# Combining two results of a graph layer: node halves in partition halves, paired transposes, row-half products

**Trace summary.** One profiled execution on the slowest core, in us unless ns is written; L12 is line 12 of the kernel. 1 busy time (PEld: TensorE's weight loads), 2 busy tenths in 40 slices (PEclk: granted clock), 3 DMA queues, 4 the chain that ended last, 5 costly groups with the idle time before them and its releaser, 6 DMA issues. The chain is left out here.

```text
span 3408.3 us, 57748 instructions
## 1 busy us (share of the span) xinstructions
PE 2807.4 (82%) x14868; PEld 1465.5 (43%) x14868; DVE 2520.8 (74%) x4284; ACT 2389.1 (70%) x2995; POOL 1979.7 (58%) x1052
## 2 busy tenths in 40 slices
PE   7884666666686699999999999999997886895995
PEld 5561111111143455555555555555554453553553
DVE  4357999999924778888888888888885898334666
ACT  1335888888822688888888888888885775223765
POOL 1006999999901477777777777777774001003655
PEclk9566999999955799999999999999999998895998
DMA  4105778777700499999999999999997000000000
GB/s 151 32 19 135 208 206 206 207 208 205 208 25 16 82 180 184 184 184 184 185 185 184 184 184 184 184 184 185 184 184 128 1 0 27 1 1 16 9 1 25
DMA packets 1142304, 431.27 MB, mean 127 GB/s; under 512 B 1104416, under 2 KB 1105504, under 8 KB 1141088
## 3 DMA queue, kind: packets, MB, share of 16 engines
q1 hardware_dynamic: 1142240, 430.47, 59.6%
HBM read 153.48 MB, written 6.29 MB: 47 GB/s over the span
## 5 line engine op out<-in xcount | busy, mean ns | idle before, releaser
L1281 POOL TENSOR_TENSOR Ln<-Z,Hn 128x1024 f16<-128x1024 f32 x512 | 1093.1, 2135 | 342.1 <-ACT Hn L1441 339.7
L1490 DVE CUSTOM_DVE_ANT_0 Z<-psS,neg 128x1024 f32<-128x1024 f32 x512 | 625.2, 1221 | 170.5 <-PE psS L1326 145.6
L1431 ACT ACTIVATE Z<-Z,nb,TS 128x1024 f32<-128x1024 f32 x512 | 630.5, 1231 | 121.8 <-DVE nb L1500 120.0
L802 POOL TENSOR_TENSOR X<-elu,cc 128x1024 f32<-128x1024 f32 x256 | 612.0, 2429 | 41.8 <-DVE elu L864 17.3
L1441 ACT ACTIVATE Hn<-Z 128x1024 f16<-128x1024 f32 x512 | 541.1, 1057 | 53.5 <-ACT Z L1431 40.2
L1326 PE MATMUL psS<-XT,GT 128*128 (+1 forms) x2048 | 528.9, 381 | 3.7 <-DVE mx L1490 1.5
L1342 PE MATMUL psAtt<-EH,XP 128*128 128x512 f16 x1024 | 392.0, 383 | 48.5 <-DMA EL<-Ln 46.1
L1343 PE MATMUL psAtt<-EL,XP 128*128 128x512 f16 x1024 | 391.6, 382 | 0.0
L885 ACT ACTIVATE elu<-v,aggP 128x1024 f32<-128x1024 f32 x256 | 294.2, 1149 | 93.3 <-DVE v L856 83.9
L819 PE MATMUL psB<-BS,SEL 128*128 (+1 forms) x512 | 163.3, 402 | 237.3 <-DVE v L856 219.5
L856 DVE SCALAR_TENSOR_TENSOR v<-hT,aggP,psB 128x1024 f32<-128x1024 f32 x256 | 325.6, 1272 | 26.2 <-PE psB L819 26.0
(11 more groups left out here) (325 smaller groups left out, 4950.9 us busy)
## 6 DMA issues: line engine op xcount, KB each, us to landing
cc<-coef_rows SPq DMA_DIRECT2D x512, 256.0 KB, 4.1
EH<-Hn SPq DMA_TRANSPOSE x512, 3.3
EL<-Ln SPq DMA_TRANSPOSE x512, 3.3
adjT<-in_adjT SPq DMA_DIRECT2D x4, 1024.0 KB, 15.3
adjn<-in_adj SPq DMA_DIRECT2D x8, 512.0 KB, 4.0
xTi<-in_xT SPq DMA_DIRECT2D x4, 512.0 KB, 8.0
adjT<-adjH SPq DMA_DIRECT2D x1, 2048.0 KB
xT_batch<-in_xT SPq DMA_DIRECT2D x8, 256.0 KB, 3.7
```

The source lines that it names most:

```text
L802: pool.tensor_tensor(out=y[:, k, :], in0=el[:, k, :], in1=cc[:, k, :], op=ALU.mult)\
L1281: pool.tensor_tensor(out=Ln[:, r, :], in0=Z[:, r, :], in1=Hn[:, r, :], op=ALU.subtract)\
L1431: act.activation(Z[:, r, :], Z[:, r, :], ACT.Exp, bias=nb[:, r:r + 1], scale=TS[q][:, 0:1], accum_out=rs[q][:, t:t + 1]).then_inc(S["exps" ...
L1490: dve.tensor_tensor_reduce(out=Z[:, r, :], in0=psS[t % 2][:, :], in1=neg[:, t, :], scale=1.0, scalar=LOWEST, op0=ALU.add, op1=ALU.max, acc ...
```

**Old kernel.**

- time, median of 3: 3408.39 us
- the profiled execution's own time, and its span: 3410.1 us, 3408.3 us
- TensorE busy: 2807.4 us, 82%
- VectorE (DVE) busy: 2520.8 us, 74%
- ScalarE (ACT) busy: 2389.1 us, 70%
- GpSimd (POOL) busy: 1979.7 us, 58%
- stage of the combination: from 946.9 us (load of X) to 1090.2 us (end of the last addition to X)
- last instruction of the edge stage's sum copies before it: about 947 us

**Task.**

```python
def attn_scores(f):
    return jnp.tanh(f @ fcW + fcb) @ av          # fcW: 64 x 128
...
g = jnp.einsum('bne,benf->bnf', coefs1, all_he)  # from the edge stage
pair = jnp.stack([industry, g], axis=2)
coefs2 = jax.nn.softmax(attn_scores(pair), axis=-1)
out = jnp.einsum('bnk,bnkf->bnf', coefs2, pair)
x = _layernorm(x + out)
```

**Modification.**

`IND` keeps tile t and tile t+4 side by side, and g is kept as `gP`, 128 partitions: the first 512 nodes' features in the upper half of the partitions, the others' in the lower. One 128x128 transpose now turns two tiles at once; the products run from row halves, with `fcW` loaded twice. GpSimd does the tanh subtraction and the addition to X. The mix reads g from PSUM. The loop with lanes is replaced by unrolled batches, each engine with an order of its own. The edge stage copies its sum once per batch instead of twice.

```diff
@@ l0_industry
-                    dve.tensor_tensor(out=IND[:, t, :, :], in0=psI[t % 4][:, :, :],
+                    dve.tensor_tensor(out=IND[:, t % 4, :, t // 4, :], in0=psI[t % 4][:, :, :],
@@ l0_edges
-                            pe.wait_ge(S["g"], 2 * b)
+                            pe.wait_ge(S["g"], b)
...
-                    for hf in range(2):
-                        act.activation(gT[:, bass.ds(b, 1), cols(hf, HALF)].squeeze(1), psA[cols(hf, D), :], ACT.Copy)\
-                            .then_inc(S["g"], 1)
+                    act.activation(gP[:, bass.ds(b, 1), :].squeeze(1), psA[:, :], ACT.Copy).then_inc(S["g"], 1)
@@ l0_combine
+    Q = NT // 2
+        indT = two("indT", [P, HALF])
+        T1 = two("T1", [P, N])
+        T2 = two("T2", [P, N])
+        d = two("dmix", [P, NT, D])
+        wt = two("wt", [P, NT])
+        psT = m.ps("psT", [P, HALF])
+        psD = m.ps("psD", [P, HALF])
+        psG = [m.ps(f"psGn{q}", [P, HALF]) for q in range(2)]
+        psI = m.ps("psFi", [P, N])
+        psF = m.ps("psFg", [P, N])
...
+                def turn_industry(b):
+                    if b:
+                        pe.wait_ge(S["indT"], b)
+                    for t in range(Q):
+                        last = pe.transpose(psT[:, cols(t)], IND[:, t, b, :, :].rearrange("p h f -> p (h f)"),
+                                            st["ident"][:, :])
+                    last.then_inc(S["turned_i"], 1)
+                def turn_g(b):
+                    if b >= 2:
+                        pe.wait_ge(S["d3"], b - 1)
+                    for t in range(Q):
+                        last = pe.transpose(psG[b % 2][:, cols(t)], gP[:, b, cols(t)], st["ident"][:, :])
+                    last.then_inc(S["turned_g"], 1)
+                def fc(ps, src):
+                    for h in range(2):
+                        rows = slice(D * h, D * h + D)
+                        last = pe.matmul(ps[:, cols(h, HALF)], st["fcW"][rows, :], src[rows, :], start=True, stop=True)
                     return last
...
+                turn_industry(0)
+                for b in range(B):
+                    if b + 1 < B:
+                        turn_industry(b + 1)
+                    fc_industry(b)
+                    fc_g(b)
+                    turn_g(b)
+                    if b:
+                        difference(b - 1)
+                difference(B - 1)
...
+            @block.gpsimd
+                def subtract_tanh(b):
+                    q = b % 2
+                    pool.wait_ge(S["tanh1"], b + 1)
+                    pool.wait_ge(S["tanh2"], b + 1)
+                    pool.tensor_tensor(out=T1[q][:, :], in0=T1[q][:, :], in1=T2[q][:, :], op=ALU.subtract)\
+                        .then_inc(S["t"], 1)
...
+                for b in range(B):
+                    subtract_tanh(b)
+                    if b:
+                        add_x(b - 1)
+                add_x(B - 1)
...
+                copy_industry(0)
+                for b in range(B):
+                    if b + 1 < B:
+                        copy_industry(b + 1)
+                    subtract(b)
+                    if b:
+                        to_sigmoid(b - 1)
+                        weigh(b - 1)
+                        add_g(b - 1)
```

More of the change, by code:

```diff
@@ L288, in _ @@
                                  (hT_neg[0:E, :], w["HT"]), (hT_neg[E:P, :], w["HT"]),
-                                 (h_neg[:, :, :], w["H"]), (st["fcW"][:, :], w["fcW"]), (st["fcb"][:, :], w["fcb"]),
+                                 (h_neg[:, :, :], w["H"]), (st["fcW"][0:D, :], w["fcW"]), (st["fcW"][D:P, :], w["fcW"]), (st["fcb"][:, :], w["fcb"]),
                                  (st["av"][:, 0:1], w["av"])):
@@ L292, in _ @@
                     n += 1
-                assert n == 13
+                assert n == 14
                 def load_x(b, l):
@@ L311, in _ @@
                 dve.memset(ones[:, :], 1.0).then_inc(pro["avb"], 1)
-                dve.wait_ge(loaded, 16 * 13)
+                dve.wait_ge(loaded, 16 * 14)
                 dve.wait_ge(pro["avb"], 1)
@@ L525, in edge @@
                     pe.matmul(psN_[l][:, 0:1], agT_[l][0:D, :, :], wvec[:, 2:3], start=True, stop=True)
-                    pe.matmul(psN_[l][:, E:2 * E], st["fcW"][:, :], he_[l][0:D, :], start=True, stop=True)\
+                    pe.matmul(psN_[l][:, E:2 * E], st["fcW"][0:D, :], he_[l][0:D, :], start=True, stop=True)\
                         .then_inc(S["edge_ps"], 1)
@@ L709, in _, with l0_edges @@
                 high(B - 1)
-def l0_edges(nc, st, gT, y):
+def l0_edges(nc, st, gP, y):
     J = E // 2
@@ L907, in _, with l0_combine, two, paired @@
                 copy_sum(B - 1)
-def l0_combine(nc, w, st, X, IND, gT):
-    LANES = 2
+def l0_combine(nc, w, st, X, IND, gP):
+    Q = NT // 2
     with ExitStack() as ctx:
         m = Mem(nc, ctx)
[L917 to L938, removed]
+        def two(name, shape):
+            return [m.sb(f"{name}{q}", shape) for q in range(2)]
+        indT = two("indT", [P, HALF])
[8 more added lines that the diff above has]
+        psF = m.ps("psFg", [P, N])
+        S = {k: m.sem("comb_" + k) for k in ("turned_i", "turned_g", "indT", "fc1", "fc2", "tanh1", "tanh2", "t", "diff", "w", "w1",
+                                             "d", "d2", "d3", "x")}
         x_loaded = m.sem("comb_x_loaded")
+        def paired(v):
+            return v.rearrange("p (h t) f -> p t h f", t=Q)
+        def g_rows(b):
+            return psG[b % 2][:, :].rearrange("p (t h f) -> p t h f", h=2, f=D)
         with nc.Block() as block:
@@ L948, in _ @@
             def _(pe):
[L949 to L952, removed]
-                    return last
[L955 to L959, removed]
-                    for t in range(NT):
-                        pe.transpose(psF[l][0:D, cols(t)], indb[l][:, t, :], st["ident"][:, :])
-                        last = pe.transpose(psGn[l][:, t, :], gb[l][:, cols(t)], st["ident"][0:D, 0:D])
-                    last.then_inc(S["tr"], 1)
@@ L965, in fc_industry @@
[L965 to L977, removed]
-                    last.then_inc(S["diff"], 1)
@@ L980, in _ @@
-                each_lane(pe, [turn, fc_industry, fc_g, difference])
+                def turn_industry(b):
[11 more added lines that the diff above has]
+                    last.then_inc(S["turned_g"], 1)
@@ new lines, in fc, with fc_industry @@
+                def fc(ps, src):
+                    for h in range(2):
+                        rows = slice(D * h, D * h + D)
+                        last = pe.matmul(ps[:, cols(h, HALF)], st["fcW"][rows, :], src[rows, :], start=True, stop=True)
+                    return last
+                def fc_industry(b):
+                    pe.wait_ge(S["indT"], b + 1)
+                    if b:
+                        pe.wait_ge(S["tanh1"], b)
+                    fc(psI, indT[b % 2][:, :]).then_inc(S["fc1"], 1)
@@ new lines, in fc_g, with difference @@
+                def fc_g(b):
+                    if b:
+                        pe.wait_ge(S["tanh2"], b)
+                    fc(psF, gP[:, b, :]).then_inc(S["fc2"], 1)
+                def difference(b):
+                    q = b % 2
+                    pe.wait_ge(S["t"], b + 1)
+                    if b:
+                        pe.wait_ge(S["w"], b)
+                    for t in range(NT):
+                        last = pe.matmul(psD[:, t:t + 1], T1[q][:, cols(t)], st["av"][:, 0:1], start=True, stop=True)
+                    last.then_inc(S["diff"], 1)
@@ L982, in _ @@
+                turn_industry(0)
[5 more added lines that the diff above has]
+                    turn_g(b)
+                    if b:
+                        difference(b - 1)
+                difference(B - 1)
             @block.scalar
             def _(act):
[L984 to L994, removed]
+                def tanh_industry(b):
                     act.wait_ge(S["fc1"], b + 1)
-                    act.activation(T1[l][:, :], psF[l][:, :], ACT.Tanh, bias=st["fcb"][:, 0:1]).then_inc(S["tanh1"], 1)
-                def tanh_g(b, l):
+                    if b >= 2:
+                        act.wait_ge(S["diff"], b - 1)
+                    act.activation(T1[b % 2][:, :], psI[:, :], ACT.Tanh, bias=st["fcb"][:, 0:1]).then_inc(S["tanh1"], 1)
@@ L999, in tanh_g, with weight @@
+                def tanh_g(b):
                     act.wait_ge(S["fc2"], b + 1)
-                    act.activation(T2[l][:, :], psF[l][:, :], ACT.Tanh, bias=st["fcb"][:, 0:1]).then_inc(S["tanh2"], 1)
-                def weight(b, l):
+                    act.activation(T2[b % 2][:, :], psF[:, :], ACT.Tanh, bias=st["fcb"][:, 0:1]).then_inc(S["tanh2"], 1)
+                def weight(b):
                     act.wait_ge(S["diff"], b + 1)
-                    act.activation(wt[l][:, :], psD[l][:, :], ACT.Tanh, scale=0.5).then_inc(S["w"], 1)
@@ L1007, in _ @@
```

(78 more changed lines are left out.)

**Estimate beforehand.** TensorE's own work was taken to bound the combination: 2 x 10 + 6 x 5.5 + 7 = 60 us, giving back 83 us, plus perhaps 2 from one sum copy; forecast 3325 us, range 3308 to 3356.

**Outcome.** Faster: a run takes 2.9% less time than it did.

The kernel takes 3312.3 us (median of four runs, 3307.37 to 3314.36), against 3408.69 us before (median of four runs, one more than the three of the table above). The ratio of the runs is 0.9714, 95% interval [0.9697, 0.9731]. The profiled execution took 3314.36 us with a span of 3312.4 us. The forecast was 3325 us, 3308 to 3356.

A forecast was written before the change was run, and what follows sets the result against it.

The forecast's parts named there:

- TensorE bounds the stage: Combination stage, 947 to 1090.2 us: TensorE's own work, busy 31.07 in every 35 us, sets the time; removed copies lie beside it.
- The forecast's case for a slower kernel: Combination: row halves don't overlap, single PSUM tiles chain each batch, 18.4 us, 147 in all, kernel 3412 us; slower: chance 0.02.
- The clock: Combination: one 5.5 us run of transposes and paired products brings 2.4 GHz after two batches; overlap without it, 3347 us.
- Row halves overlap: Combination's products: two row halves run side by side like the edge stage's column halves, about 3.6 us instead of 7.1.
- two slow batches of 10 us and six of 5.5: Combination: batch times before and after the clock rises; with 7 us more, 60 us for the stage.
- The single sum copy: Edge stage: one sum copy in place of two gives perhaps 2 us more.
- GpSimd's part: Combination: GpSimd's 2.4 us subtraction and its addition of about 1.5 us fit into a 5.5 us batch.

**Why the prediction was right, and what it sized wrongly.**

The main cause of the measured 96 us is that the combination of the first layer, the stage that mixes industry and g, went from 143.3 to 53.0 us: TensorE bounded it, its work was shortened and freed of waits, and its granted clock went from 0.50 (1.2 GHz) to mostly 1.00 (2.4 GHz).

**TensorE bounds the stage: held.** The forecast took TensorE's own work as the limit and left out the copies of the other engines. Afterwards TensorE was busy 14.03 of 15 us in the middle of the stage. With its order alone put back to one batch at a time, the combination took 95.6 us. The forecast's case for a slower kernel, a chain of 147 us made of every step of a batch, needed that order and products without overlap together; neither came about.

**The clock: held, and it was the largest single part.** The forecast had seen that 64-row products never raised the clock and that it had risen after a run of 128-row transposes; it expected 2.4 GHz after two batches, and the clock was at 0.96 on average right behind the first. With both product halves read from the same 64 rows, the combination took 102.7 us, with TensorE busy for 60 us without a break and the clock at 0.50. With all 128 rows at work against zero weights, and still no overlap, it took 57.9 us with the clock at 1.00. The columns streamed are the same in these two, so the difference of 44.8 us is the clock. Of the rest of the 90.3 us, 40.6 came before it, from the new order and the paired transposes with the clock still low (143.3 to 102.7 us: about 15 us of turnarounds and 24 of transposes), and 4.9 after it, from the overlap. The parts lean on each other: in the old order, 128-row products alone brought 16.5 us, from 143.3 to 126.8. What the clock answers to (the rows switched on, or the data read) is not settled by this; in a stage before, products of 64 rows kept a clock of 1.00 from 152 to 156 us that had risen behind 128-row transposes. The Trainium skill, page "TensorE: Matmul & The Clock Gate", section "What's actually happening", says that the default state is throttled and that activity releases it; the traces agree in that the clock rose during streams of work and was at 0.50 after pauses, but they also hold 14 us of 64-row products without a pause at 0.50 to the end.

**Row halves overlap: held, but its price depends on the clock.** The forecast had 3.6 us a batch for the products at 1.2 GHz instead of 7.1, by analogy with two column halves of the edge stage. They did overlap: at 1.2 GHz the first batch's two products started at 941.86 us and were through at 945.6, 3.7 us, and four records took 2.08 us there and 1.13 at 2.4 GHz. The same Trainium skill page, in the section "Packing small matmuls — row/col tiling", says that tiles in different row groups run at the same time, and these rows agree. But overlap on top of the clock is worth only 57.9 - 53.0 = 4.9 us; what the two row halves were worth beyond that, products over all 128 rows gave too.

**The steps that were mis-sized.** The stage was put at 60 us and took 53.0. The forecast gave two slow batches of 10 us and six of 5.5; only the first ran at 1.2 GHz throughout, and a batch at 2.4 GHz took about 5.1 us. Two dips to 1.2 GHz, within 951 to 957 and 972 to 978 us, were not foreseen. They made their batches 6.3 us long. There was none with products over all 128 rows, nor with the tanh subtraction on DVE, and in both TensorE had hardly a gap, where after the change it waited several times for some tenths of a microsecond; whether such gaps bring the dips was not tested, and their cause stays open. The single sum copy was given "perhaps 2 us" and was worth 8.0 us in the two profiles; with two copies put back alone the kernel took 3322.96 us instead of 3312.3. Only 0.6 us a batch of that is the copy; the other part, at the first batch boundary, is that TensorE's clock came back one step earlier, after a pause that was 0.5 us shorter. The two errors, 7 and 6 us, point the same way. Less the 2.4 us by which the last stretch was longer, they make the 10.6 us between the forecast and the profiled execution of 3314.36 us; the median lies another 2.1 us lower, and runs scatter by more than that.

**GpSimd's part: its time was right, its side effect missed.** The subtraction took 2.35 us (2.4 forecast) and fitted beside TensorE. But while it ran, DVE's sigmoid step on 8 columns took 0.8 to 1.2 us instead of 0.17 in seven of the eight batches, and through the mix it held up the transposes of g. With the subtraction on DVE, the combination took 48.0 us and the kernel 3303.64, in one run. The move to GpSimd costs about 5 us of the gain. How much of that is the held-up step itself is not shown: TensorE's waits for the mix came to 2 us after the change, and 2.6 us are products that met no dip of the clock with the subtraction on DVE.

**What to carry to other kernels.**

Read the granted clock beside TensorE's busy time: a stage of full busy time at 0.50 went here from 102.7 to 57.9 us without one streamed column less, once its products used all 128 rows. Where products contract over 64 rows, put two halves of the data on the two halves of the partitions; if that can't be done, padding with zero weights brought 44.8 us here, where the two row halves brought 49.7 (102.7 to 53.0), in an order free of waits, and 16.5 us in the old order. Price a copy at a hand-over by the pause that it leaves on TensorE and by the clock that the pause costs, not by its length alone: one copy of 0.60 us in place of two in 1.21 was worth 8 us over eight batches.

**What the runs showed of the hardware.**

A small DVE instruction can be held until a GpSimd instruction ends. On the timeline after the change, the sigmoid step, 172 ns when GpSimd is idle, begins in the middle of GpSimd's subtraction and ends with it (971.73 + 2.36 = 974.09, and 973.06 + 1.05 = 974.11), while the subtraction that reads PSUM keeps its 0.69 us beside it:

```profile
971.73 2.36 POOL L1031 TENSOR_TENSOR T<-T 128x1024 f32<-128x1024 f32 x1
971.88 0.69 DVE L1059 TENSOR_TENSOR dmix<-IND,psGn 128x512 f32<-128x512 f32 x1 [0.86 <-POOL X L1038]
...
973.06 1.05 DVE L1064 TENSOR_SCALAR wt<-wt 128x8 f32<-128x8 f32 x1 [0.49 <-ACT wt L1016]
```

The Trainium skill, page "SBUF — State Buffer", section "SBUF: two separate sides", describes this as an exclusive lock on the port pair that DVE and GpSimd share, in which the later one waits for the whole instruction; the row agrees. With the differences in the batch's own turn, a DVE product of two SBUF operands took 2.72 us instead of 0.69 beside the same subtraction, in two of the eight batches (in five the sigmoid step was the one held, for 2 us), which fits that page's rule for operations with two SBUF inputs; the timeline of that kernel:

```profile
977.04 2.34 POOL L1029 TENSOR_TENSOR T<-T 128x1024 f32<-128x1024 f32 x1 [6.18 <-ACT T L1008]
977.21 2.72 DVE L1069 TENSOR_TENSOR dmix<-dmix,wt 128x512 f32<-128x512 f32 x1
```
